# Three half-precision passes for the attends of key tiles 0 and 1, and a ring of seven exponentials

**Trace summary.** The page is one execution under the profiler, slowest core; times in us unless marked ns, Lnnn a source line. Parts: engine busy times, 40 slices in busy tenths (PEclk is TensorE's granted clock), DMA queues, the critical chain, the costliest instruction groups (busy, mean ns, idle before and its releaser), DMA issues.

```text
span 1960.0 us, 38838 instructions
## 1 busy us (share of the span) xinstructions
PE 1760.5 (90%) x14819; PEld 1021.2 (52%) x14819; DVE 1296.0 (66%) x2015; ACT 1148.6 (59%) x1806; POOL 1089.4 (56%) x766
## 2 busy tenths in 40 slices
PE   8798899999999999999999999999999879894079
PEld 7685444554555455455545544554555346662068
DVE  3986555567556665765665675557656549798976
ACT  0454566566666666666666566656656636697700
POOL 2034677666767666676767676666767710174100
PEclk9899999999999999999999999999999989997589
DMA  8340001000100100010001001000100100145624
GB/s 324 103 158 28 28 15 32 19 15 15 42 22 15 42 15 15 15 48 15 15 15 49 15 16 42 22 15 15 42 15 22 42 21 0 47 181 203 222 76 128
DMA packets 73076, 106.52 MB, mean 54 GB/s; under 512 B 26032, under 2 KB 47792, under 8 KB 72912
## 3 DMA queue, kind: packets, MB, share of 16 engines
q1 hardware_dynamic: 63280, 86.08, 13.5%
q10 hardware_dynamic: 7136, 9.44, 1.3%
q0 software_dynamic: 2496, 8.80, 1.3%
HBM read 72.17 MB, written 31.78 MB: 53 GB/s over the span
## 4 chain that ended last, share of the span: by engine, by line
PE 67%; DVE 14%; ACT 10%; issue 5%; DMA 2%; POOL 1%; ACTq 0%; DVEq 0%; SPq 0%; POOLq 0%
PE ps L608 16%; PE ps L622 14%; PE ps L564 10%; PE ps L642 5%; ACT probs L913 5%; PE ps L651 5%; PE ps L826 4%; PE ps L852 4%; PE ps L585 4%; DVE G L1579 2%; DVE umax L1582 2%; DMA wo_raw<-wo_t 2%; PE ps L633 2%; PE ps L520 1%; DVE nmax L1297 1%
## 5 line engine op out<-in xcount | busy, mean ns | idle before, releaser
L913 ACT ACTIVATE probs<-ps,sc 128x640 f32<-128x640 f32 x640 | 508.4, 794 | 490.9 <-PE ps L608 485.8
L1297 DVE TENSOR_REDUCE nmax<-ps 128x2 f32<-128x640 f32 x640 | 525.9, 822 | 360.9 <-PE ps L585 354.8
L466 POOL TENSOR_TENSOR psum_p<-psum_p,probs 128x640 f32<-128x640 f32 x384 | 615.3, 1602 | 238.6 <-ACT probs L913 223.1
L622 PE MATMUL ps<-probs,v_part 128*64 128x320 f32 x2560 | 418.6, 448 | 0.0
L466 POOL TENSOR_TENSOR psum_p<-probs 128x640 f32<-128x640 f32 x128 | 197.4, 1543 | 201.7 <-ACT probs L913 201.6
L622 PEld LDWEIGHTS ps<-probs,v_part 128*64 128x64 f32 x2560 | 156.0, 136 | 163.9 <-issue 81.6
L585 PE MATMUL ps<-KH,QH 64*128 64x320 f16 x1280 | 194.2, 300 | 27.2 <-DVE nmax L1297 26.5
L608 PE MATMUL ps<-QH,KL 64*128 64x320 f16 x1280 | 192.4, 297 | 0.0
L608 PE MATMUL ps<-QH,dk_hi 64*128 64x320 f16 x1024 | 159.4, 308 | 18.5 <-ACT probs L913 14.3
L608 PEld LDWEIGHTS ps<-QH,dk_hi 64*128 64x128 f16 x1024 | 49.2, 93 | 221.2 <-ACT probs L913 126.1
L608 PE MATMUL ps<-QL,dk_hi 64*128 64x320 f16 x1024 | 154.1, 298 | 0.0
(11 more groups left out here) (237 smaller groups left out, 3345.7 us busy)
## 6 DMA issues: line engine op xcount, KB each, us to landing
inv_all<-inv_scratch SPq DMA_DIRECT2D x126, 160.0 KB, 3.1
xbuf<-x_t SPq DMA_DIRECT2D x32, 512.0 KB, 3.6
u_scratch<-ubuf SPq DMA_DIRECT2D x48, 320.0 KB, 2.2
uin<-u_scratch SPq DMA_DIRECT2D x30, 512.0 KB, 4.1
h_scratch<-h_all POOLq DMA_DIRECT2D x8, 640.0 KB, 3.9
h<-h_scratch SPq DMA_DIRECT2D x8, 640.0 KB, 4.4
h_scratch<-h SPq DMA_DIRECT2D x8, 640.0 KB, 4.3
hin<-h_scratch SPq DMA_DIRECT2D x10, 512.0 KB, 5.1
```

The source lines that it names most:

```text
L466: pool.tensor_tensor(dst, src, probs[:, N % RING, :, :], ALU.add).then_inc(sum_done, 1)
L622: last = mm(av[64 * h:64 * h + 64, :], v_part[S // 2 % 2][:, j, c:c + 64], probs[:, N % RING, h, :], start=j == 0, stop=j == TT - 1)
L913: fn(probs[:, N % RING, :, :], score, ACT.Exp, scale=S_SCORE).then_inc(prob_ready, 1)
L1297: v.tensor_reduce(nmax[:, S % 2, 2 * t:2 * t + 2, half], peak, op=ALU.max, axis=AX.X, negate=True).then_inc(top_free, 1)
```

**Timings so far.**

| what | us |
|---|---|
| median of 3 runs (lowest to highest) | 1961.93 (1960.1 to 1963.29) |
| the profiled execution: own time, span | 1961.76, 1960.0 |
| PE busy, from 900 to 1100 us of the span | 194.59 of 200 |
| DVE, ACT and POOL busy in the same stretch | 124.15, 127.33, 137.96 |
| granted TensorE clock in that stretch | 1.00 |
| attend, L622, PE: 2560 matmuls | 418.6 |
| row maximum, L1297, DVE: mean of one | 0.822 |
| low part of Q, L1285 (`lo_part`, step 1), DVE: mean of one | 0.884 |
| low part of Q, L1285, DVE: idle time before it, in 64 of them, for ACT QH L920 | 55.5 |
| `top_tile`, L585, PE: idle time before it, for DVE L1297 | 26.5 |

**Computes.**

```
scores = einsum('bqhk,bshk->bhqs', Q, K) / sqrt(64)
attn   = softmax(scores, axis=-1)
out_h  = einsum('bhqs,bshk->bqhk', attn, V)
```

**Patch.** The float32 attend of key tiles 0 and 1 (score tiles 0, 1, 5 and 6 of each slot) becomes three float16 passes: high values times high exponentials, rests of the values times high exponentials, high values times rests of the exponentials. ACT copies these four exponential tiles to float16 (`prob_high`), DVE subtracts to get the rests (`prob_low`), ACT and DVE do the same for the values of these key tiles (`v_hi`, `value_low`, once in two slots). `o_high` moves from the end of step 0 to step 2. The ring has seven tiles in place of eight.

```diff
-RING = 8
+RING = 7
-        v_part = [place(f"v_part{i}", [128, TT, 256], F32, a) for i in range(2)]
+        v_part = [place(f"v_part{i}", [128, TT - 2, 256], F32, a) for i in range(2)]
+        v_hi = [place(f"v_hi{i}", [128, 2, 256], F16, a) for i in range(2)]
+        v_lo = [place(f"v_lo{i}", [128, 2, 256], F16, a) for i in range(2)]
+        p_lo = [place("p_lo0", [128, 2, HT], F16, a)]
...
+        p_hi = [place(f"p_hi{i}", [128, 2, HT], F16, a) for i in range(2)]
+        p_lo.append(place("p_lo1", [128, 2, HT], F16, a))
...
+        n_parts = lambda N: 2 * (N // TT) + N % TT
...
             def attend(N):
...
-                pe.wait_ge(prob_ready, N + 1)
-                for h in range(2):
-                    c = 128 * (S % 2) + 64 * h
-                    last = mm(av[64 * h:64 * h + 64, :], v_part[S // 2 % 2][:, j, c:c + 64], probs[:, N % RING, h, :], start=j == 0, stop=j == TT - 1)
+                C = S // 2 % 2
+                if j < 2:
+                    pe.wait_ge(p_lo_ready, n_parts(N) + 1)
+                    passes = [(v_hi[C][:, j, :], p_hi[j]), (v_lo[C][:, j, :], p_hi[j]), (v_hi[C][:, j, :], p_lo[j])]
+                else:
+                    pe.wait_ge(prob_ready, N + 1)
+                    passes = [(v_part[C][:, j - 2, :], probs[:, N % RING, :, :])]
+                for n, (vt, pt) in enumerate(passes):
+                    for h in range(2):
+                        c = 128 * (S % 2) + 64 * h
+                        last = mm(av[64 * h:64 * h + 64, :], vt[:, c:c + 64], pt[:, h, :], start=j == 0 and n == 0, stop=j == TT - 1)
...
+            def prob_high(N):
+
+                act.wait_ge(prob_ready, N + 1)
+                if N >= TT:
+                    act.wait_ge(av_done, N - TT + 1)
+                fn(p_hi[N % TT][:, :, :], probs[:, N % RING, :, :], ACT.Copy).then_inc(p_hi_ready, 1)
...
             def act_slot(S):
...
                     exponentials(N)
+                    if p == 0:
+                        prob_high(N)
+                    if p == 2 and S >= 2:
+                        o_high(S - 2)
...
                         save_half(2 * S)
+                        prob_high(10 * S + 6)
...
-                    if p == 0 and S >= 2:
-                        o_high(S - 2)
+                    if p == 0:
+                        prob_high(10 * S + 1)
+                    if p == 3:
+                        prob_high(10 * S + 5)
...
+            def prob_low(N):
+                dve.wait_ge(p_hi_ready, n_parts(N) + 1)
+                v.tensor_tensor(p_lo[N % TT][:, :, :], probs[:, N % RING, :, :], p_hi[N % TT][:, :, :], ALU.subtract).then_inc(p_lo_ready, 1)
+
+            def value_low(C):
+                dve.wait_ge(v_hi_ready, C + 1)
+                v.tensor_tensor(v_lo[C % 2][:, :, :], small.rearrange("p (j n) -> p j n", n=256), v_hi[C % 2][:, :, :], ALU.subtract).then_inc(small_free, 1)
...
             def dve_slot(S):
...
+                    if p == 1:
+                        prob_low(10 * S + 1)
                     if p == 1 and S + 2 < SLOTS:
                         lo_part(0, S + 2)
+                    if p == 3 and S % 2 == 0 and S // 2 + 1 < SLOTS // 2:
+                        value_low(S // 2 + 1)
...
+                    if p == 4:
+                        prob_low(10 * S + 6)
                     if top_use(S, p, 1):
                         maximum(*top_use(S, p, 1))
+                    if p == 0:
+                        prob_low(10 * S)
                     if p == 3 and S + 1 < SLOTS:
                         join_halves(S + 1)
+                    if p == 3:
+                        prob_low(10 * S + 5)
```

More of the change, by code:

```diff
@@ L243, in build @@
         norm_chain = sem("norm_chain")
+        p_hi_ready, p_lo_ready, v_hi_ready = sem("p_hi_ready"), sem("p_lo_ready"), sem("v_hi_ready")
         score_ready, prob_ready, sum_done = sem("score_ready"), sem("prob_ready"), sem("sum_done")
@@ L966, in small_read @@
                     act.wait_ge(av_done, max(0, 20 * (C - 1)))
-                    j, n = 2 * part, min(2, TT - 2 * part)
-                    fn(v_part[C % 2][:, j:j + n, :], small[:, 0:n * 256].rearrange("p (j n) -> p j n", n=256), ACT.Copy).then_inc(small_free, 1)
+                    j, n = 2 * part - 2, min(2, TT - 2 * part)
+                    if part:
+                        fn(v_part[C % 2][:, j:j + n, :], small[:, 0:n * 256].rearrange("p (j n) -> p j n", n=256), ACT.Copy).then_inc(small_free, 1)
+                    else:
+                        fn(v_hi[C % 2][:, :, :], small.rearrange("p (j n) -> p j n", n=256), ACT.Copy).then_inc(v_hi_ready, 1)
                 elif kind == "X":
@@ L1455, in _ @@
             low_x(3, 2)
+            value_low(0)
             stats1(5)
```

**After the run.** Run time went up by 5.5%.

The changed kernel takes 2070.22 us (median of 4 runs, 2067.64 to 2071.98), before it was 1962.11 us in the same comparison: a ratio of 1.0551 with a 95% interval of 1.0533 to 1.0569, 108 us slower. The profiled execution has a span of 2070.2 us.

A forecast was written before the change was run, and what follows sets the result against it. PE was taken to bound the attention loop (busy 194.6 of 200 us). Per slot 1.4 + 0.7 - 0.4 = 1.7 us, 109 us slower in 64 slots, gave 2070 us, range 1965 to 2125.

The forecast's parts named there:

- DVE waits for POOL: On DVE: an instruction reading and writing SBUF alone waits for POOL's sum, ending some 0.7 us after it.
- Step 1, 1.4 us a slot: Subtraction for tile 1 meets POOL's sum of tile 2; the maximum and PE's next top tile come about 1.4 us late.
- The prediction's row of one slot: Step 1 timings: POOL's sum of tile 2 ends at 1062.05; the maximum would end at 1064.5 in place of 1063.13.
- Step 4, 0.7 us a slot: Subtraction for tile 6 meets a POOL sum in the same way and the attend behind it waits: 0.7 us a slot.
- The gain, 0.4 us a slot: On PE, three float16 passes replace each float32 attend (0.40 against 0.54 us): some 0.4 us a slot, 26 us in all.
- The attend in step 1 gives nothing: Of the four changed attends, the one in step 1 gains nothing, since PE waits there for an exponential anyway.
- The sum: Per slot 1.4 + 0.7 - 0.4 = 1.7 us slower, 109 us in 64 slots.
- the 20.2 us of the prediction: Length of one slot of the attention loop, taken as about 20.2 us.
- The rival: Subtractions run beside POOL without waiting, before the low part of Q; the 26 us come out, about 1936 us; faster: chance 0.17.

**Why the prediction was right in its sum, and where its terms were off.**

**The main cause.** The kernel is 108 us slower because four new subtractions a slot on DVE and POOL's sums of the exponentials do not run side by side: the one that comes second waits. DVE then does its row maxima late and delivers the rests late, and PE, which bounds the loop, stands still for both. With POOL's sums narrowed in both kernels the change costs 11 us (1951.6 against 1940.5) in place of 108, and the subtraction's median falls from 1.42 to 0.82 us. With the four subtractions left out the changed kernel takes 1960.97 us, the time of before. A part of the price reaches PE through its clock, which after some of these stalls was granted at the lower of its two levels, 1.2 in place of 2.4 GHz. On average it was 0.955 of full speed, before it was 0.963, so some 40 us more lie at the lower level. At half speed a PE that never waits loses half of them, so an estimate of this part is up to 20 of the 108 us.

**DVE waits for POOL: right.** The prediction took from one row, a DVE instruction that began with a sum of POOL and ended 0.7 us after it, that the subtraction would do the same. That row was the longest of its 64 (their median is 0.88 us), but the subtraction does: one of 2.12 us begins 0.10 us after a sum of 1.53 us and ends 0.69 us behind it. It also works the other way round, so that POOL's two sums take 3.90 us when DVE comes with them. The low part of Q on DVE, which reads one operand from PSUM, never waits: 64 of them take 872 to 885 ns in the changed kernel. The Trainium skill ("SBUF — State Buffer", section "Who interferes with whom") says that a DVE instruction with two SBUF inputs contends with a GpSimd instruction that reads SBUF, and one with at most one SBUF input, outside the two-port modes, does not; by that rule the subtraction of two SBUF tiles waits and the low part of Q doesn't, and the trace agrees, with 2.12 us and 0.88 us. The same page (section "SBUF: two separate sides") says that whichever starts first holds the port pair for the whole instruction; the trace agrees where one start is clearly ahead, with 2.12 us for the subtraction where POOL began 0.10 us before it, and 3.73 us for POOL's two sums where the subtraction began 0.16 us before them. Where the starts are 0.01 us apart the recorded starts don't tell which goes first: POOL's is the earlier, and it is POOL that waits, with 3.90 us for the two sums.

**Step 1, 1.4 us a slot: right in kind, wrong in how often, and so too large.** The prediction let every subtraction of tile 1 arrive just behind the start of POOL's sum of tile 2. With the subtractions of tiles 0 and 1 alone the kernel took 2017.15 us, 56 us over none: 0.88 us a slot on average. But in the first four of a sample's eight slots the way from exponential 4 to 5, where the stall falls, is longer by 0.16 us or less; it is 4.34 us longer in the fifth and 1.05 to 1.13 in the last three. Two starts that close are a tie, and a tie can't be called from a row: of the 64 subtractions of tile 1 in the changed kernel only 24 last over 1.0 us, and for the others it was POOL that waited. DVE's next instruction begins a little before the end of its predecessor (a maximum from 1013.80 to 1014.62, the subtraction at 1014.54), so the prediction had put DVE's start too late.

In the fifth slot of each sample but the first the small steps of the second norm, five elements wide, stand between the subtractions and wait for POOL as well (1.36 us for one of them). There the way from exponential 4 to 5 is 3.6 us longer than before in the changed kernel on average; in the sixth it is 1.13 us longer, in each of the others 0.55 or less. The clock has a share in the fifth: behind the same wait of 2.21 us the way is 2.3 us longer in the two samples whose clock stayed at the upper level, and 4.8 to 5.1 in the four where it was at the lower one for most of it. The prediction's row of one slot could show neither.

**Step 4, 0.7 us a slot: right in kind, and close in size partly by luck.** The prediction put the size down without a sum, and for tile 6 alone. The subtractions of tiles 5 and 6 add the other 53 us, 0.83 us a slot. Here nearly all come second: 62 and 64 of the 64 last over 1.0 us. PE waits 32.0 us in all for rests, and the maximum behind the subtraction of tile 6 comes late too.

**The gain, 0.4 us a slot: right, and confirmed with everything else in place.** With both kinds of rests left out, but with ACT's copies, three passes and seven exponentials, the kernel took 1939.63 us: 22.8 us less than before, 0.36 us a slot against 0.4. The granted clock is part of it: it was 0.965 on average against 0.963, by the same estimate some 5 us. The attend in step 1 gives nothing, as was said: from exponential 3 to 4 that kernel gains 0.5 us in 63 slots together.

**The step that was missed: the rests of the values.** The prediction gave them no term. They cost 21.3 us (1960.97 against 1939.63), 0.33 us a slot, nearly all that the passes gave. The buffer in which the values are made was freed by ACT's copy; now DVE's subtraction frees it for two of the five key tiles, in a later step, and PE waits up to 0.6 us to refill it, 12.6 us in all. With these waits the clock is lower too (0.961 on average against 0.965), an estimated 8 us.

**The sum.** In us a slot, forecast and measured by leaving parts out one after another (another order could share the amounts a little differently):

```
                            forecast   measured
passes, copies, ring          -0.4       -0.36
rests of the values            0         +0.33
subtractions, tiles 0 and 1   +1.4       +0.88
subtractions, tiles 5 and 6   +0.7       +0.83
sum                           +1.7       +1.68
```

The forecast of 2070 us was met to the microsecond by luck, because an overrated term and a missing one cancel: 0.52 too much in step 1, and 0.33 and 0.13 too little in the values and in step 4. A slot is also 22.0 us long on average (the exponentials start from 170.48 to 1576.3 us), not the 20.2 us of the prediction; that entered no term.

**The rival.** Subtractions that run beside POOL without waiting were to give 1936 us. With the waits for POOL's whole sums taken away in both kernels the change is still 11 us slower, and in that kernel PE still waits 12.6 us for the buffer that the rests of the values free; so that side was not within reach by the absence of the waits alone.

**What to carry to other kernels.**

Before moving work to an engine with idle time, look for what it can't run beside: here 168 of the 256 subtractions, each of two SBUF tiles, came second to a sum of POOL and lasted over 1.0 us, up to 2.12 us in place of 0.82, since they had to wait for the rest of a sum of 1.54 us. Read who frees each shared buffer before and after a change: a subtraction that frees one later than a copy did took back 21 of 23 us. And where two starts are within 0.1 us in a trace, price both orders. A stall can also cost more than its own length, where the granted clock falls behind it.

**What was not expected of the hardware.**

Instructions of five elements on DVE are as exposed to POOL as those of 640. One of the second norm, which ends 0.02 us after the sum beside it:

```profile
1036.06 1.54 POOL L474 TENSOR_TENSOR psum_p<-psum_p,probs 128x640 f32<-128x640 f32 x1 [0.87 <-ACT probs L928]
...
1036.26 1.36 DVE L1221 TENSOR_SCALAR rs<-bn 128x5 f32<-128x5 f32 x1
```

It takes 1.36 us, and 0.17 in the sample where the same line takes least. It reads one SBUF tile, so instructions with two are not the only ones that wait here. A float16 pass over two heads in two column halves costs 0.13 to 0.16 us, the price of a pass over two heads in two row halves. A single matmul of 256 columns beside them takes 0.11 us (starts at 1043.17 and 1043.28), by an estimate 0.14 for 320, so both kinds run their two heads together.
